# Expert pairs served as triples, couples and singles, in place of couples and singles

## The edit

The 32 pairs are served as 6 triples ("T"), 4 couples and 6 singles. A triple is three pairs of one expert, 384 columns, in four units of 128 channels; two units share one split of the weights. Whether 6 triples and the rest fit the counts of the experts depends on the draw, so GpSimd works out two assignments (all whole triples up to six in the order of the experts, or the same with the first triple left out) and a flag, set by the number of pairs left over from couples, picks one. The ranking matmuls move to after the second unit of shared group 0 and the route is sent after the second unit of group 2. The L0 weights come in three transfers, the shared gate weight is loaded before the third block of `x`, and the order of some steps of ScalarE, VectorE and GpSimd in the head changes. The last item's down products go to a bank of `gu`.

```diff
+    N_TRIPLE, N_DOUBLE, N_SINGLE = 6, 4, 6
+    N_MEMSETS, N_TABLES = 19, 18
     RAW_SLOTS, SPLIT_SLOTS, DN_SLOTS, X_SLOTS, PROD_SLOTS = 5, 3, 3, 3, 3
-    ITEMS = "SSFFFSFFSFFSFFSFFFSS"
+    ITEMS = "SSTFTSTFTSFTFTSS"
...
         for i, kind in enumerate(ITEMS):
-            double = kind != "S"
-            halves = 2 if double else 1
...
+            parts = {"S": 1, "F": 2, "T": 4}[kind]
+            unit_item += [i] * parts
+            unit_half += list(range(parts))
+            item_pos.append({"T": 3 * n_t, "S": 3 * N_TRIPLE + n_s, "F": 3 * N_TRIPLE + N_SINGLE + 2 * n_d}[kind])
+            item_seq.append(n_s if kind == "S" else n_t + n_d)
+            n_t, n_d, n_s = n_t + (kind == "T"), n_d + (kind == "F"), n_s + (kind == "S")
+            item_unit.append(item_unit[-1] + parts)
+            item_outs.append(item_outs[-1] + {"S": 1, "F": 2, "T": 3}[kind])
...
+        fast_units = [u for u in range(N_UNITS) if ITEMS[unit_item[u]] != "S"]
+        plain_units = [u for u in range(N_UNITS) if ITEMS[unit_item[u]] == "S"]
+        split_units = [u for u in fast_units if ITEMS[unit_item[u]] == "F" or unit_half[u] % 2 == 0]
+        last_users = [u + 1 if ITEMS[unit_item[u]] == "T" else u for u in split_units]
+        fast_items = [i for i in range(N_ITEMS) if ITEMS[i] != "S"]
...
+        BUILD_UNIT = [u for u in range(2, N_UNITS) if ITEMS[unit_item[u]] == "S"]
+        SCALE_AT = {0: (4, 5), 1: (6, 7), 12: (8, 9, 10, 11), 23: (12, 13, 14, 15)}
+        LOW_AT = {0: (0, 1), 1: (2, 3), 6: (4,), 7: (5,), 12: (6, 7), 17: (8,), 18: (9,), 23: (10, 11), 24: (12,),
+                  25: (13,), 30: (14,), 31: (15,)}
...
+        def split_of(u):
+
+            return max(t for t, v in enumerate(split_units) if v <= u)
+
+        def half_of(u):
+
+            return unit_half[u] // 2 if ITEMS[unit_item[u]] == "T" else unit_half[u]
+
+        def parts_of(u):
+
+            if ITEMS[unit_item[u]] == "T":
+                return [(unit_half[u] % 2, slice(0, 3 * S))]
+            return [(c, slice(c * 2 * S, (c + 1) * 2 * S)) for c in range(2)]
+
+        def width_of(u):
+
+            return 3 * S if ITEMS[unit_item[u]] == "T" else GT
 
         def sb(name, shape, dt=F32):
...
 
+        def down_bank(i):
+
+            return yy[:, i % 2, :] if i < N_ITEMS - 1 else gu[:, N_UNITS % 2, :]
+
...
-            sp.dma_start(w0[:, 0:W0_FIRST * P], w0a_d).then_inc(w0_in[0], 16)
-            sp.dma_start(w0[:, W0_FIRST * P:], w0b_d).then_inc(w0_in[1], 16)
+            sp.dma_start(w0[:, 0:W0_PARTS[0] * P], w0a_d).then_inc(w0_in[0], 16)
+            sp.dma_start(w0[:, W0_PARTS[0] * P:W0_PARTS[1] * P], w0b_d).then_inc(w0_in[1], 16)
+            sp.dma_start(w0[:, W0_PARTS[1] * P:], w0c_d).then_inc(w0_in[2], 16)
             load_x(0)
             load_x(1)
+            sp.dma_start(sh_raw[:, 0, :], sh_gate_d).then_inc(shg_in, 16)
             load_x(2)
-            sp.dma_start(sh_raw[:, 0, :], sh_gate_d).then_inc(shg_in, 16)
             load_x(3)
             sp.dma_start(sh_raw[:, 1, :], sh_up_d).then_inc(shu_in, 16)
...
-                def run_sum(k, by):
-                    link(pool.tensor_tensor(counts[:, k + 1, :, E:2 * E], counts[:, k, :, E:2 * E],
-                                            counts[:, k, :, E - by:2 * E - by], ALU.add))
-
+                def run_sum(t, channels, k):
+                    by = 1 << k
+                    link(pool.tensor_tensor(t[:, k + 1, 0:channels, E:2 * E], t[:, k, 0:channels, E:2 * E],
+                                            t[:, k, 0:channels, E - by:2 * E - by], ALU.add))
+
+                def both(t):
+                    return t.rearrange("p (v e) -> p v e", v=1).broadcast_to([ROWS, 2, E])
+
+                n = counts[:, 0, 1, E:2 * E]
+                sums, so_far = counts[:, 3, :, E - 1:2 * E], odd[:, 3, :, E - 1:2 * E - 1]
                 pool.wait_ge(counts_ready, 1)
                 for k in range(3):
-                    run_sum(k, 1 << k)
-                link(pool.tensor_tensor(ahead[:], counts[:, 3, :, E:2 * E], counts[:, 0, :, E:2 * E], ALU.subtract))
-                link(pool.tensor_tensor(d_pos[:], ahead[:, 0, :], rank[:], ALU.add))
-                link(pool.tensor_tensor(d_pos[:], d_pos[:], counts[:, 3, 1, 2 * E - 1:2 * E].broadcast_to([ROWS, E]), ALU.add))
-                link(pool.tensor_tensor(in_double[:], counts[:, 0, 0, E:2 * E], rank[:], ALU.subtract))
+                    run_sum(counts, 2, k)
+                link(pool.tensor_scalar(sums[:, 2, :], sums[:, 0, :], -1.0, 0.0, ALU.add, ALU.max))
+                link(pool.tensor_scalar(most[:], sums[:, 0:3:2, :], cap[:], None, ALU.min))
+                link(pool.tensor_scalar(most[:], most[:], 3.0, None, ALU.mult))
+                link(pool.tensor_tensor(rest[:], most[:, :, 0:E], most[:, :, 1:], ALU.subtract))
+                link(pool.tensor_tensor(rest[:], rest[:], both(n), ALU.add))
+                link(pool.tensor_tensor(t_pos[:], most[:, :, 0:E], both(rank[:]), ALU.add))
+                link(pool.tensor_tensor(in_t[:], most[:, :, 1:], t_pos[:], ALU.subtract))
+                link(pool.tensor_scalar(in_t[:], in_t[:], 0.0, None, ALU.is_gt))
+                pool.tensor_tensor(ahead[:], sums[:, 1, 0:E], rank[:], ALU.add).then_inc(rest_ready, 1)
+                pool.wait_ge(rest_ready, 1)
+                link(pool.tensor_tensor(pos[:], both(ahead[:]), most[:, :, 1:], ALU.subtract))
+                pool.wait_ge(odd_ready, 1)
+                for k in range(3):
+                    run_sum(odd, 2, k)
+                link(pool.tensor_tensor(pos[:], pos[:], so_far, ALU.subtract))
+                link(pool.tensor_tensor(pos[:], pos[:], so_far, ALU.subtract))
+                link(pool.tensor_tensor(pos[:], pos[:], odd[:, 3, :, 2 * E - 1:2 * E].broadcast_to([ROWS, 2, E]), ALU.add))
+                link(pool.tensor_tensor(in_double[:], both(behind[:]), odd[:, 0, :, E:2 * E], ALU.subtract))
                 link(pool.tensor_scalar(in_double[:], in_double[:], 0.0, None, ALU.is_gt))
-                link(pool.tensor_tensor(d_pos[:], d_pos[:], ahead[:, 1, :], ALU.subtract))
-                link(pool.tensor_tensor(d_pos[:], d_pos[:], in_double[:], ALU.mult))
-                link(pool.tensor_tensor(pos[:], d_pos[:], ahead[:, 1, :], ALU.add))
-                pool.tensor_tensor(own_pos[:], pos[:], own[0:ROWS], ALU.mult).then_inc(places_ready, 1)
+                link(pool.tensor_tensor(pos[:], pos[:], in_double[:], ALU.mult))
+                link(pool.tensor_tensor(pos[:], pos[:], so_far, ALU.add))
+                link(pool.tensor_tensor(t_pos[:], t_pos[:], pos[:], ALU.subtract))
+                link(pool.tensor_tensor(t_pos[:], t_pos[:], in_t[:], ALU.mult))
+                link(pool.tensor_tensor(pos[:], pos[:], t_pos[:], ALU.add))
+                link(pool.tensor_scalar(flag[:], odd[:, 3, 0, 2 * E - 1:2 * E], float(E), None, ALU.is_equal))
+                link(pool.tensor_tensor(one_pos[:], pos[:, 1, :], pos[:, 0, :], ALU.subtract))
+                link(pool.tensor_scalar(one_pos[:], one_pos[:], flag[:], None, ALU.mult))
+                link(pool.tensor_tensor(one_pos[:], one_pos[:], pos[:, 0, :], ALU.add))
+                pool.tensor_tensor(own_pos[:], one_pos[:], own[0:ROWS], ALU.mult).then_inc(places_ready, 1)
 
             def w_lo(k, n):
...
-                x1_lo(g)
             choose()
+            x1_lo(1)
+            x1_lo(2)
             find_order()
+            x1_lo(3)
             pool.wait_ge(lora_a_hi_done, 1)
             pool.tensor_tensor(lora_a_lo[:], l2_raw[:, 1, :], lora_a_hi[:].bitcast(F32),
                                ALU.subtract).then_inc(lora_a_lo_done, 1)
...
-                    pe.wait_ge(w0_in[0 if ob < W0_FIRST else 1], 16)
+                    pe.wait_ge(w0_in[[ob < last for last in W0_PARTS].index(True)], 16)
                     mm = pe.matmul(place, w0[:, ob * P:(ob + 1) * P], y_kron[:, bs, :].rearrange("p b o -> p (b o)"),
...
                         shared_down(g - 1, c + NC - 2)
-                    if g == 1 and c == 0:
+                    if g == 0 and c == 1:
                         rank_experts()
-                    if g == 2 and c == 0:
+                    if g == 2 and c == 1:
                         send_route()
 
             for g in range(NG):
...
                     if double:
-                        for c in range(2):
-                            cs = slice(first_col + c * P, first_col + (c + 1) * P)
-                            mm = split3(gu[:, bank, c * 2 * S:(c + 1) * 2 * S], split_hi[:, st, cs], split_lo[:, st, cs],
-                                        xd[:, xt, 0, :].bitcast(F32R), xd[:, xt, 1, :].bitcast(F32R), True, True)
+                        for c, ps in parts_of(u):
+                            cs, n_cols = slice(first_col + c * P, first_col + (c + 1) * P), ps.stop - ps.start
+                            mm = split3(gu[:, bank, ps], split_hi[:, st, cs], split_lo[:, st, cs],
```

(166 more changed lines are left out.)

77 lines of the change are left out of this document (29 added, 48 removed).

## The computation

```python
x = x + einsum(x, (cond_8-weighted sum of 8 masked weights)) + bias        # L0
w, sel = top_k(softmax(cond_8), 2); w = w / w.sum()                         # L1: 2 of 8 experts per sequence
y = shared_mlp(x)                                                          # gate, up 128 -> 512, gelu(g) * u, down
for each sequence b, each of its 2 experts e:                               # 32 pairs (sequence, expert)
    y[b] += w * (gelu(x[b] @ gate[e]) * (x[b] @ up[e])) @ down[e]           # 128 -> 512 -> 128
x = x + y
x = x + x @ (W_base + 2 * sum_e cond[b, e] * A_e B_e) + b_base              # L2: one 128x128 weight per sequence
e = argmax(cond_8[b]); x = x + (silu(up_e(x)) * gate_e(x)) @ down_e         # L3
```

## Where the time went without the edit

| | |
|---|---|
| median of 3 runs | 149.48 us (148.63 to 150.63) |
| the profiled execution | 149.02 us, its span 147.7 us |
| TensorE matmul | 144.3 us busy, 98% of the span |
| VectorE, ScalarE, GpSimd | 75%, 67%, 46% |
| granted TensorE clock | full in all stretches |
| idle gaps of TensorE by its waits | 0.8 us (its sequencer), 0.3 us (the second L0 weight transfer) |
| chain that ended last | TensorE 91%, VectorE 3%, DMA 3% |
| busy from 50 to 60 us | TensorE 10.0 us, ScalarE 8.37, GpSimd 7.71, VectorE 7.49 |
| busy from 20 to 28 us | TensorE 8.0 us, VectorE 6.68, ScalarE 4.20, GpSimd 3.60 |
| GpSimd's ordering of the pairs | 12 steps, 23.2 to 26.6 us |
| the last L0 weight's landing | TensorE goes on at 5.12 us |

### Profiler output for the unedited kernel

How to read it: one execution, slowest core, us unless ns; L and a number is a source line. 1 busy time by engine, 2 the same in 40 slices (tenths; PEclk the granted TensorE clock), 3 DMA queues, 4 the chain that set the end, 5 groups by cost and what they waited for, 6 DMA issues and landing times.

```text
span 147.7 us, 3750 instructions
## 1 busy us (share of the span) xinstructions
PE 144.3 (98%) x1062; PEld 135.9 (92%) x1062; DVE 110.8 (75%) x245; ACT 99.4 (67%) x202; POOL 68.3 (46%) x99
## 2 busy tenths in 40 slices
PE   7999999999999999999999999999999999999994
PEld 7897778888889999999999999999999998999993
DVE  3799787977577777796796978787767746678884
ACT  3437755445568779889787796874897592975551
POOL 6445925300002478676685855854876478000000
PEclk9999999999999999999999999999999999999999
DMA  4960000008988339789589379688679898001223
GB/s 113 361 240 4 0 0 2 2 0 267 356 299 281 119 111 326 258 284 313 203 273 329 78 262 348 171 273 276 231 248 308 304 329 338 2 20 53 63 68 89
DMA packets 16724, 28.07 MB, mean 190 GB/s; under 512 B 1600, under 2 KB 11712, under 8 KB 16704
## 3 DMA queue, kind: packets, MB, share of 16 engines
q1 hardware_dynamic: 16272, 27.69, 56.3%
q10 hardware_dynamic: 432, 0.14, 0.4%
HBM read 23.11 MB, written 1.05 MB: 164 GB/s over the span
## 4 chain that ended last, share of the span: by engine, by line
PE 91%; DVE 3%; DMA 3%; ACT 0%; issue 0%; SPq 0%
PE gu L496 14%; PE gu L498 14%; PE gu L497 14%; PE gu L651 10%; PE yy L496 8%; PE yy L498 8%; PE yy L497 8%; PE yy L695 5%; PE gu L766 5%; DMA w<-w0b_dram 3%; PE yy L723 3%; PE yy L801 2%; DVE wbotT L1125 1%; PE gu L513 1%; DVE r_t L1009 1%; DVE xT L1142 1%
## 5 line engine op out<-in xcount | busy, mean ns | idle before, releaser
L465 POOL TENSOR_TENSOR split_lo<-raw,split_hi 128x512 fp32r<-128x512 f32 x24 | 29.4, 1225 | 39.8 <-ACT split_hi L896 39.6
L496 PE MATMUL gu<-xd,split_hi 128*128 128x256 f32 x96 | 27.6, 288 | 0.0
L498 PE MATMUL gu<-xd,split_lo 128*128 128x256 f32 x96 | 27.1, 283 | 0.0
L497 PE MATMUL gu<-xd,split_hi 128*128 128x256 f32 x96 | 27.1, 283 | 0.0
L1248 DVE TENSOR_TENSOR yy<-gelu_s,gu 128x512 f32<-128x512 f32 x24 | 16.7, 695 | 12.9 <-PE gu L498 7.0
L905 ACT ACTIVATE gelu_s<-gu 128x512 f32<-128x512 f32 x32 | 19.1, 597 | 10.0 <-PE gu L498 6.2
L497 PEld LDWEIGHTS gu<-xd,split_hi 128*128 128x128 f32 x96 | 18.3, 191 | 0.2
L496 PEld LDWEIGHTS gu<-xd,split_hi 128*128 128x128 f32 x96 | 18.3, 190 | 0.2
L498 PEld LDWEIGHTS gu<-xd,split_lo 128*128 128x128 f32 x96 | 18.3, 191 | 0.0
L921 ACT ACTIVATE prod_hi<-yy 128x512 fp32r<-128x512 f32 x24 | 14.4, 600 | 5.7 <-DVE yy L1248 4.4
L472 POOL TENSOR_TENSOR dn_lo<-raw,dn_hi 128x256 fp32r<-128x256 f32 x24 | 17.3, 720 | 2.0 <-ACT dn_hi L913 1.9
(11 more groups left out here) (188 smaller groups left out, 343.3 us busy)
## 6 DMA issues: line engine op xcount, KB each, us to landing
raw<-skw_dram SPq DMA_DIRECT2D x20, 768.0 KB, 4.7
xd<-x_hl SPq DMA_DIRECT2D x24, 128.0 KB, 3.6
w<-w_dram SPq DMA_DIRECT2D x6, 386.5 KB, 3.9
raw<-w_dram SPq DMA_DIRECT2D x6, 386.5 KB, 4.3
xT<-xT_dram SPq DMA_DIRECT2D x4, 256.0 KB, 4.5
outT_dram<-x3T SPq DMA_DIRECT2D x15, 64.0 KB, 1.6
xs<-xT SPq DMA_DIRECT2D x8, 64.0 KB, 3.6
w<-w0b_dram SPq DMA_DIRECT2D x1, 384.0 KB, 3.9
```

The lines of the kernel that those rows point to most:

```text
L465: pool.tensor_tensor(split_lo[:, t % SPLIT_SLOTS, :], raw[:, i % RAW_SLOTS, h * I:(h + 1) * I], split_hi[:, t % SPLIT_SLOTS, :].bitcast(F3 ...
L496: pe.matmul(out, w_hi, m_hi, start=start, stop=False)
L497: pe.matmul(out, w_hi, m_lo, start=False, stop=False)
L498: return pe.matmul(out, w_lo, m_hi, start=False, stop=stop)
```

## Forecast, written ahead of the run

The prediction took TensorE to bound the kernel, so only its own pace or a new stall counts. Its terms, -1.8 - 0.4 + 1.0 = -1.2 us, gave 148.2 us, with 145.8 to 150.4 in 8 of 10 cases.

## Measured

Slower: a run takes 3.2% more time than it did.

The changed kernel took 153.57 us in the median (153.29 to 153.81), the kernel before 149.06 us on the same chip: ratio 1.032, 95% interval 1.026 to 1.038. It is slower by 4.5 us, above the forecast range. The profiled execution has a span of 152.0 us in place of 147.7.

What follows compares the result with a forecast made beforehand.

Steps and rivals of the forecast that it cites:

- The bound: Where the change acts, TensorE was taken as the bound: nine tenths of the chain of waits, idle gaps summing to 1.1 us.
- The pace of 384 columns: On TensorE, a 384-column matmul was estimated to follow the last after 0.176 us, between 0.119 and 0.23 us.
- the 1.8 us: Expert stage: TensorE's sum falls from 73.0 to 71.2 us, mostly from two singles that become parts of wider items.
- ScalarE, VectorE and GpSimd work falls slightly, so I expect no new stall there: Helping engines beside TensorE's items: slightly less work, fewer weights loaded, so no new stall; no size given.
- The ranking stall: Head: ranking matmuls behind the second shared unit wait about 1 us for the second expert; counted as +1.0 us.
- The L0 transfers: Head: with the last L0 weights in two transfers, four matmul records go before the last landing, saving some 0.4 us.
- The longer ordering on GpSimd: Head: the longer chain of small GpSimd steps starts earlier and should end before its answer is needed; no time added.
- The other side: Strongest slower case: ranking stall and late route, with doubled assignment on GpSimd, cost 3 to 4 us together, giving 151.5 us.

## Review

### Why the prediction was wrong

The forecast was 148.2 us, 1.2 us less than before: 1.8 us off the expert stage, 0.4 us off the L0 transfers, and 1.0 us on for a stall. It took 153.57 us.

- **The cause.** The change is slower for two reasons that add. First, the ranking matmuls stand ahead of shared units whose work is ready and wait 1.6 us for the second expert; that stretch took 34.65 us in place of 32.63. Second, the shorter units of a triple let VectorE's order hold TensorE in the expert stage, which took 79.97 us in place of 77.67. With the ranking one unit later and VectorE's low part ahead of the next product, and nothing else changed, the kernel took 149.45 us, 0.999 of the kernel before (0.995 to 1.004). So these two are the main cause, shown. Each edit alone gave ratios of 1.023 and 1.015 where the change as it stands has 1.032. The second edit made in the kernel before gained nothing (1.008), so it is the triples that need it.
- **The bound.** That TensorE is the bound, and that only its own pace or a new stall counts, held.
- **The pace of 384 columns.** Estimated at 0.176 us between 0.119 and 0.23, measured 0.17 to 0.18. The count of matmuls and the 1.8 us worked out from it hold as sums, but they assume that TensorE never waits.
- **The step that failed: "ScalarE, VectorE and GpSimd work falls slightly, so I expect no new stall there".** VectorE's work did not fall: it rose by 2.8 us over the span. And the step compared sums of work, when what counts is the time of one unit. A couple's unit gives TensorE 18 x 0.119 = 2.15 us, a triple's 9 x 0.175 = 1.58 us. Between the end of one unit's up part and the down product of the unit before it lie one down and one up part: 1.43 + 0.72 = 2.15 us for couples, 1.58 us for triples. In that time VectorE has to make a product (0.56 us at 384 columns, 0.70 us at 512) and the low part (0.55 or 0.69 us), and between them come the semaphores, and behind them outputs and LoRA steps. Where a couple meets a triple this is 0.70 + 0.69 us and more against 1.58 us. VectorE was 75% busy before and after; the average did not show it. With the low part first the expert stage took 77.51 us, 2.5 us less.
- **The register reads.** TensorE's 16 register reads, hidden in the kernel before, showed as waits of 0.1 to 0.4 us ahead of up parts. With the reads moved to later units, the waits moved along and the time stayed (ratio 1.035); with the low part first on VectorE, one of 0.12 us was left. In their place came two waits of 0.3 us for GpSimd's low parts of weights.
- **What the triples still pay.** Even then the expert stage is level with before (77.5 against 77.67 us) and not 1.8 us shorter. With 12 couples and 8 singles in the changed kernel, in VectorE's old order, it took 77.17 us, so the triples brought no gain even in the better order. Two waits are left that come from a triple's third output, which VectorE adds one unit later than the other two: 0.4 us at a couple's first down product, which needs the bank free, and 0.8 us at the first L2 matmul. There the third output and those of the last two singles wait for one another, at 125.23, 125.78 and 126.33 us in the changed kernel, and 1.19 us pass between the last LoRA matmul and the first L2 matmul; in the kernel before it was 0.33 us. With couples and singles alone both waits were gone, and it was 0.33 us again (123.39 to 123.72 us). That it is the third output and nothing else about the triples is read from the traces; no run took it away by itself.

```profile
125.23 0.35 DVE L1350 SCALAR_TENSOR_TENSOR yT<-yy,pos_w,yT 128x128 f32 x1 [0.33 <-DVE yT L1350]
125.78 0.35 DVE L1350 SCALAR_TENSOR_TENSOR yT<-yy,pos_w,yT 128x128 f32 x1 [0.20 <-DVE yT L1350]
126.33 0.35 DVE L1350 SCALAR_TENSOR_TENSOR yT<-gu,pos_w,yT 128x128 f32 x1 [0.20 <-DVE yT L1350]
```

- **The head, the size of the stall.** The ranking stall was seen, at 1.0 us net. It was 1.6 us, and the stretch grew by 2.0 us. The forecast had the ranking ready about 1.2 us after VectorE's first shared product; it took 1.99 us (14.83 to 16.82). The term was too small because the second expert's 64x8 operation was priced as small; it took 1.23 us, running beside a GpSimd operation of 1.28 us that ended at the same moment. With the ranking later, the stretch was 33.37 us in place of 34.65. The Trainium skill (SBUF — State Buffer, "SBUF: two separate sides") says that a VectorE instruction with two SBUF inputs and a GpSimd one that reads SBUF share a pair of ports, and that whichever starts first gets the pair for all of its instruction while the other fully blocks. The trace agrees: 14.73 to 15.96 us against 14.67 to 15.95 us. So does the run with couples and singles alone: begun 0.62 us into GpSimd's operation, the same one took 0.69 us and ended with it, and TensorE waited 1.2 us. The warning stood in the trace of before too: there a 64x8 operation of the same kind took 1.15 us, from 9.38 us, beside GpSimd's work from 9.24 us.
- **The L0 transfers.** The 0.4 us did not come: the first shared matmul started at 12.20 us after and at 12.22 before. The wait for the last of these transfers varies more than that between profiles, from 0 to 0.9 us.
- **The longer ordering on GpSimd.** It ran from 21.2 to 31.0 us, and the matmul that sends the route came at 34.05 us without a wait; the doubled assignment cost nothing, as forecast.
- **The other side, named as 151.5 us,** had the right first half (the ranking stall) and the wrong second (a late route). The loss in the expert stage was not among the rivals.

### What to carry to other kernels

When a unit of a software pipeline gets shorter, recheck each chain between two of its steps against the new length of one unit, in the order in which the helping engines take their work; a share of 75% busy says nothing of that. Place a small matmul that depends on a long chain of small steps where its input is ready by the slowest of the traces, as it holds all matmuls behind it. Read waits of TensorE from the distance of starts: of the expert stage's waits, some 5 us by the starts with the slower restarts (0.9 us of it ahead of the first L2 matmul), the list of waits showed 1.2 us. And when one wait is taken away, look at what comes up behind it.

### What the runs showed of the hardware

- TensorE's pace in this kernel is 0.1195 us at 256 columns, 0.1745 us at 384 and 0.232 us at 512, nearly in proportion. The first matmul behind a wait is followed some 0.08 us later than the pace (64.06 to 64.26 us in the changed kernel, 0.20 in place of 0.12), so each such wait costs that on top of itself.
- The 16 register reads in TensorE's stream left no wait above 0.11 us behind them in the kernel before, and waits of 0.1 to 0.4 us with the triples and VectorE's old order. The waits moved when the reads were moved. What sets their size is not shown.
- A 64x8 VectorE operation took 0.22 us alone. Begun just behind a GpSimd operation on 128x512 it took 1.23 us, and begun 0.62 us into one 0.69 us; each time it ended with it.
